# Two-layer graph attention and expert FFN on one core: weight halves prepared inside the first attention, the opening reordered, x1 formed channel-major and the router logits taken from it on four column groups

## The edit

- Weights: each piece is loaded raw, split into both halves by VectorE, and stored as f16 to two DRAM scratch tensors during steps 26 to 77 of the first attention (one piece a step, two in the last twelve), in a part of xc that is not used yet. The halves are loaded from there behind the second attention. The splits in and behind the decoder are gone.
- Opening: f1 comes as two more columns of the Xw product for each tile and one 104-row transpose instead of 16 matmuls; the Xw stores go in between steps 5 and 11; of the first layer norm's tiles GpSimd takes one in four instead of one in two.
- Decoder: the elu of the first product lacks its "- 1" (one VectorE operation less a unit); a shift of the decoder bias makes up for it.
- x1: ScalarE applies the last batch norm, VectorE adds a channel-major x, TensorE transposes, ScalarE copies to x1, VectorE takes the statistics tile by tile.
- Logits: matmuls of the centred router weights (padded to 32 columns) with x1 channel-major, on four column groups, then 7 transposes and a multiplication by 1/std; the normalised rows are made by ScalarE beside it.

```diff
@@ the weight split @@
+        def pieces_at(g):
+            pieces = []
+            if T <= g < 3 * T - (PIECES - 2 * T):
+                pieces = [g - T]
+            elif 3 * T - (PIECES - 2 * T) <= g < 3 * T:
+                n = 2 * T - (PIECES - 2 * T) + 2 * (g - 3 * T + (PIECES - 2 * T))
+                pieces = [n, n + 1]
+            return pieces
...
+            def split_weights(n):
+                raw_w, _, high, low = w_halves(n)
+                dve.wait_ge(w_raw[n % WRING], 16 * (n // WRING + 1))
+                if n >= WRING:
+                    dve.wait_ge(w_kept[n % WRING], 16 * (n // WRING))
+                nc.vector.tensor_scalar(high, raw_w, W_SCALE, None, ALU.mult).then_inc(w_high, 1)
+                dve.wait_ge(w_high, n + 1)
+                nc.vector.scalar_tensor_tensor(low, raw_w, W_SCALE, high, ALU.mult, ALU.subtract).then_inc(w_split, 1)
...
                     apply_mask(first_slot(gp * T + t), t)
+                    for n in pieces_at(gp * T + t):
+                        split_weights(n)
@@ SyncE, first attention @@
-            for t0, t1 in zip(ends, ends[1:]):
-                sp.wait_ge(xw_copied, t1)
-                sp.dma_start(xw_dram.rearrange("(t p) f -> p t f", p=P)[:, t0:t1, :],
-                             xw_tm[:, t0:t1, :]).then_inc(xw_stored, 16)
-            sp.wait_ge(xw_stored, 64)
             for g in range(STEPS):
                 if g % 2 == 0:
                     keep(g)
+                if 4 <= g < 12 and g % 2:
+                    t0, t1 = ends[g // 2 - 2:g // 2]
+                    sp.dma_start(xw_dram.rearrange("(t p) f -> p t f", p=P)[:, t0:t1, :],
+                                 xw_tm[:, t0:t1, :]).then_inc(xw_stored, 16)
...
+                for n in pieces_at(g):
+                    sp.wait_ge(w_split, n + 1)
+                    sp.dma_start(w_source(n)[1], w_halves(n)[1]).then_inc(w_kept[n % WRING], 16)
+                    if n + WRING < PIECES:
+                        load_raw(n + WRING)
+                if g == T - 2:
+                    sp.wait_ge(stage_copied, T)
+                    for n in range(WRING):
+                        load_raw(n)
@@ SyncE, behind the second attention @@
             sp.wait_ge(xc_ready, 2 * PASSES + NB * PASSES)
-            sp.dma_start(x1[:, :, :], x_tm).then_inc(res_loaded, 16)
...
+            load_w1(6)
+            load_w1(7)
+            sp.wait_ge(h_done, 3 * UNITS)
+            for e in (3, 4, 5):
+                load_w2(e)
+            sp.wait_ge(x1t_done, KT * BN_PARTS)
+            for e in (2, 3, 4, 5):
                 load_w1(e)
+            sp.wait_ge(x1_done, T)
+            sp.dma_start(out[0:NP, :].rearrange("(t p) f -> p t f", p=P), x1[:, :, :]).then_inc(out_written, 16)
+            sp.dma_start(out[NP:NP + P, :], x1[:, 0, :]).then_inc(out_written, 16)
+            sp.wait_ge(lgt_done, 1)
+            load_w2(6)
+            load_w2(7)
+            sp.wait_ge(xn_done, T)
+            sp.dma_start(xn_dram[0:NP, :].rearrange("(t p) f -> p t f", p=P), ptm).then_inc(xn_stored, 16)
...
@@ TensorE, opening @@
-            for b in range(BLOCKS):
-                if b >= 4:
-                    pe.wait_ge(f1_copied, b - 3)
-                for k in range(KT):
-                    last = nc.tensor.matmul(ps[0:H, b % 4, 0:BLK], wv[:, k, 0:H], buf_e[:, k, b * BLK:(b + 1) * BLK],
-                                            start=(k == 0), stop=(k == KT - 1))
-                last.then_inc(f1_done, 1)
+            pe.wait_ge(xw_copied, T)
+            nc.tensor.transpose(ps[0:T * H, 0, 0:P], f1_tok, ident[:, :]).then_inc(f1_done, 1)
@@ ScalarE, behind the decoder (the w1 and w2 high halves are gone) @@
+            for c in range(BN_PARTS):
+                cols = slice(c * BN_COLS, (c + 1) * BN_COLS)
+                for k in range(KT):
+                    nc.scalar.activation(xc[:, k, cols], xc[:, k, cols], ACT.Identity, scale=bnsc[:, k, 2:3],
+                                         bias=bnsc[:, k, 3:4]).then_inc(bn_scaled, 1)
+            for t in range(T):
+                act.wait_ge(ot_done, t + 1)
+                nc.scalar.activation(x1[:, t, :], ps[:, t % 6, 0:F], ACT.Copy).then_inc(x1_done, 1)
...
+            nc.scalar.activation(lgt[:, 0:512], ps[:, 6, :], ACT.Copy).then_inc(lgt_copied, 1)
+            nc.scalar.activation(lgt[:, 512:GT * P], ps[:, 7, 0:GT * P - 512], ACT.Copy).then_inc(lgt_copied, 1)
...
+                nc.scalar.activation(ptm[:, t, :], x1[:, t, :], ACT.Identity, scale=rstd[:, t:t + 1],
+                                     bias=mv[:, t, 0:1]).then_inc(xn_done, 1)
@@ VectorE, behind the decoder (the low halves and the normalisation are gone) @@
+                    dve.wait_ge(bn_scaled, KT * c + k + 1)
+                    nc.vector.tensor_tensor(xc[:, k, cols], xc[:, k, cols], xt_cm[:, k, cols], ALU.add).then_inc(x1t_done, 1)
+            second_stats(6)
@@ TensorE, logits @@
-            for t in range(T):
-                for k in range(KT):
-                    last = nc.tensor.matmul(ps[:, 7, t * E:(t + 1) * E], buf_e[:, k, t * P:(t + 1) * P], wg_sb[:, k, :],
-                                            start=(k == 0), stop=(k == KT - 1))
+            for j0, j1 in ((0, 4), (4, GT)):
+                for k in range(KT):
+                    for g in range(GROUPS):
+                        n0, n1 = (g * GT + j0) * P, min((g * GT + j1) * P, NP)
+                        last = nc.tensor.matmul(ps[g * EP:(g + 1) * EP, 6 + j0 // 4, 0:n1 - n0], wg_sb[:, k, :], xc[:, k, n0:n1],
+                                                start=(k == 0), stop=(k == KT - 1))
```

More of the change, by code:

```diff
@@ L48 @@
 FIRST = 2
-W2_EARLY = 12
+PIECES = 2 * E * WG
+WRING = 3
 PACKED = XRING + 2
@@ L52 @@
 CHUNK = 4
+EP = 32
+GROUPS = P // EP
+GT = -(-T // GROUPS)
 W_SCALE = 64.0
@@ L69, with build @@
 MAKE_SLOTS = (0, 2, 3)
-def build(nc, x, adj_t, w, wt, v, vec, emw_t, dmw_t, wg, bg, w1, b1, w2, b2, out):
+def build(nc, x, x_t, adj_t, w, wt, v, vec, emw_t, dmw_t, wg, bg, w1, b1, w2, b2, out):
     xw_dram = nc.dram_tensor("xw_scratch", [NP, F], F32, kind="Internal").ap()
@@ L225, in build @@
         x1_done = sem("x1_done")
-        ln2_done = sem("ln2_done")
-        tr2_done = sem("tr2_done")
-        tr2_copied = sem("tr2_copied")
+        wg_summed = sem("wg_summed")
+        wg_centred = sem("wg_centred")
+        bn_ready = sem("bn_ready")
+        bn_scaled = sem("bn_scaled")
+        x1t_done = sem("x1t_done")
+        shift_ready = sem("shift_ready")
+        xn_done = sem("xn_done")
+        lgt_done = sem("lgt_done")
+        lgt_copied = sem("lgt_copied")
         lg_done = sem("lg_done")
@@ L244, in build @@
         out_written = sem("out_written")
[L245 to L251, removed]
+        w_raw = [sem(f"w_raw{i}") for i in range(WRING)]
+        w_high = sem("w_high")
+        w_split = sem("w_split")
+        w_kept = [sem(f"w_kept{i}") for i in range(WRING)]
+        w1_loaded = sem("w1_loaded")
+        w2_loaded = sem("w2_loaded")
         b1_scaled = sem("b1_scaled")
@@ L308, in build @@
         wvb = invb[:, 0:2 * P].rearrange("p (h c) -> p h c", h=2)
-        f1row = raw[0:H, :, :].rearrange("p a n -> p (a n)")
+        xt_cm = f1b[:, :, :, :].rearrange("p a h n -> p a (h n)")
+        lgt = buf_e[:, 0, 0:GT * P]
+        f1_tok = raw[:, 1, E * F * 3 // 2 - HALF:E * F * 3 // 2 - HALF + T * H]
+        f1_rows = raw[0:T * H, 1, HALF - P:HALF]
         x_tm = x.rearrange("(t p) f -> p t f", p=P)
@@ L347, in applied, with w_source, w_halves @@
             return KT * (n * BN_PARTS + -(-nodes // BN_COLS))
[L349 to L355, removed]
+        def w_source(n):
+            e, g = n // WG % E, n % WG
+            if n < E * WG:
+                k, f = g * GRAN // FF, g * GRAN % FF
+                return w1[e, k * P:(k + 1) * P, f:f + GRAN].rearrange("p (t f) -> p t f", f=F), w1_dram[e, :, g, :]
+            return w2[e, 2 * g * P:2 * (g + 1) * P, :].rearrange("(t p) f -> p t f", p=P), w2_dram[e, :, g, :]
+        def pieces_at(g):
[6 more added lines that the diff above has]
+            return pieces
+        def w_halves(n):
+            raw_w = xc[:, 0, HALF + n % WRING * GRAN:HALF + (n % WRING + 1) * GRAN].rearrange("p (t f) -> p t f", f=F)
+            both_w = xc[:, 1, HALF + n % WRING * GRAN:HALF + (n % WRING + 1) * GRAN].bitcast(F16)
+            if n < E * WG:
+                parts = both_w.rearrange("p (a t f) -> p a t f", a=2, f=F)
+                return raw_w, both_w, parts[:, 0, :, :], parts[:, 1, :, :]
+            parts = both_w.rearrange("p (t a f) -> p t a f", a=2, f=F)
+            return raw_w, both_w, parts[:, :, 0, :], parts[:, :, 1, :]
         def inverse_by(gp):
@@ L476, in _, with load_w2 @@
                     load_inverse(k // T + 1)
+            sp.wait_ge(tanh_done, 2 * STEPS + STEPS)
+            sp.dma_start(xt_cm, x_t.rearrange("(k p) n -> p k n", p=P)).then_inc(res_loaded, 16)
             sp.wait_ge(masked, STEPS + STEPS // 2)
```

(159 more changed lines are left out.)

109 lines of the change are left out of this document (46 added, 63 removed).

## The computation

```python
# x (3327, 256), adj (3327, 3327) of 0/1; N is padded to 3328 = 26 tiles of 128 in the kernel
x = x + gnn(layernorm(x), adj)
x = x + moe_ffn(layernorm(x))

def gnn(X):                                   # 4 heads of 64
    Xw = einsum('hnd,hde->hne', Xh, W)
    att = masked_softmax(sigmoid(f1[:, :, None] + f2[:, None, :]), adj)
    Xn = batchnorm(att @ Xw)                  # first attention
    emb = batchnorm(elu(Xn @ We.T + be) + Xn) # encoder
    Y = elu((att @ emb) @ W.T)                # second attention, same att
    return batchnorm(elu(Y @ Wd.T + bd) + Y)  # decoder

def moe_ffn(x):                               # 8 experts, top 2, d_ff 1024
    logits = x @ Wg + bg
    ...                                       # softmax, top 2, renormalise
    y_e = relu(x @ W1[e] + b1[e]) @ W2[e] + b2[e]
```

## Where the time went without the edit

| what | value |
|---|---|
| median of 3 runs | 1704.55 us (1700.81 to 1705.38) |
| the profiled execution: time, span | 1701.35 us, 1699.6 us |
| busy share PE, DVE, ACT, POOL | 86%, 61%, 69%, 18% |
| one attention step: 2 tanh (L641), 1 exp (L647), 1 mask (L889), mean ns | 2 x 1668, 2961, 3624 |
| first attention ends, second begins, second ends, expert matmuls begin (chain) | 709.8, 797.1, 1117.8, 1303.0 us |

### Its profile

How to read it: one execution, slowest core, us unless ns; L and a number is a source line. 1 busy time by engine, 2 the same in 40 slices (tenths; PEclk the granted TensorE clock), 3 DMA queues, 4 the chain that set the end, 5 groups by cost and what they waited for, 6 DMA issues and landing times.

```text
span 1699.6 us, 23328 instructions
## 1 busy us (share of the span) xinstructions
PE 1454.4 (86%) x8017; PEld 839.4 (49%) x8018; DVE 1040.4 (61%) x1131; ACT 1178.5 (69%) x900; POOL 300.7 (18%) x276
## 2 busy tenths in 40 slices
PE   6959989998999999754999999976627999999996
PEld 4425445554555455333333333333626677777774
DVE  6726576767666776492565656579886454454543
ACT  4649999999999999446999999955541222222221
POOL 4121001110000100000000000000042455555543
PEclk9979999999999999876999999998658999999999
DMA  6994338996534486527889998870730222222221
GB/s 114 148 231 142 161 129 242 189 217 174 209 131 173 153 204 166 151 92 255 317 303 326 312 347 306 304 277 4 266 99 23 39 37 43 43 37 40 42 41 23
DMA packets 130274, 276.61 MB, mean 163 GB/s; under 512 B 64953, under 2 KB 110137, under 8 KB 116893
## 3 DMA queue, kind: packets, MB, share of 16 engines
q1 hardware_dynamic: 108098, 243.52, 40.1%
q0 software_dynamic: 21552, 31.96, 15.9%
q10 hardware_dynamic: 560, 0.27, 0.1%
HBM read 206.84 MB, written 110.35 MB: 187 GB/s over the span
## 4 chain that ended last, share of the span: by engine, by line
ACT 41%; PE 32%; DVE 11%; issue 7%; DMA 6%; SPq 2%; POOL 1%; DVEq 0%; POOLq 0%; ACTq 0%
ACT ring L647 21%; ACT ring L641 18%; PE ps L1428 10%; PE ps L1440 9%; PE ps L1286 5%; PE ps L1311 3%; DMA stage<-xw_scratch 2%; DMA xw_scratch<-xc 1%; PE ps L1380 1%; DVE ring L1007 1%; DVE bnst L978 1%; DVE ring L889 1%; POOL ring L521 1%; DMA w1p<-in_w 1%; DVE hb L1169 1%
## 5 line engine op out<-in xcount | busy, mean ns | idle before, releaser
L889 DVE TENSOR_TENSOR ring<-ring,mask 128x3328 f32<-128x3328 f32 x156 | 564.6, 3624 | 374.5 <-ACT ring L647 374.5
L1286 PE MATMUL ps<-ring,stage 128*128 128x416 f32 x1664 | 602.0, 523 | 47.0 <-DVE ring L889 46.9
L641 ACT ACTIVATE ring<-f1b,f2h 128x1664 f32<-128x1664 f32 x312 | 506.2, 1668 | 59.7 <-DMA e_scratch<-ring 33.1
L1286 PEld LDWEIGHTS ps<-ring,stage 128*128 128x128 f32 x1664 | 320.2, 194 | 328.8 <-issue 263.4
L647 ACT ACTIVATE ring<-ring 128x3328 f32<-128x3328 f32 x156 | 462.0, 2961 | 0.1
L1311 PE MATMUL ps<-ring,stage 128*64 128x416 f32 x1664 | 306.3, 522 | 37.9 <-DMA stage<-xw_scratch 29.2
L1440 PE MATMUL ps<-w2p,hp 128*128 x944 | 303.0, 326 | 0.8 <-DVE hp L1177 0.8
L1428 PE MATMUL ps<-xtp,w1p 128*128 128x128 f16 x2832 | 290.9, 221 | 10.2 <-DVE hb L1169 4.4
L1428 PEld LDWEIGHTS ps<-xtp,w1p 128*128 x2832 | 229.2, 98 | 78.4 <-issue 21.1
L1311 PEld LDWEIGHTS ps<-ring,stage 128*64 128x64 f32 x1664 | 121.6, 138 | 222.2 <-issue 183.2
L791 ACT ACTIVATE ysb<-ps,gate_of 128x256 f32<-128x256 f32 x59 | 28.0, 475 | 246.9 <-PE ps L1440 238.0
(11 more groups left out here) (161 smaller groups left out, 901.8 us busy)
## 6 DMA issues: line engine op xcount, KB each, us to landing
e_scratch<-ring SPq DMA_DIRECT2D x52, 1664.0 KB, 6.4
ring<-e_scratch SPq DMA_DIRECT2D x52, 1664.0 KB, 7.3
mask<-in_adj_t POOLq DMA_DIRECT2D x65, 208.0 KB, 7.4
f1b<-f_scratch SPq DMA_DIRECT2D x7, 1664.0 KB, 9.7
stage<-xw_scratch SPq DMA_DIRECT2D x182, 64.0 KB, 3.5
w1p<-in_w SPq DMA_DIRECT2D x8, 1024.0 KB, 14.3
w2p<-in_w SPq DMA_DIRECT2D x8, 1024.0 KB, 9.8
raw<-inv_scratch SPq DMA_DIRECT2D x8, 416.0 KB, 15.2
```

The source lines that it names most:

```text
L641: nc.scalar.activation(slot[:, h * HALF:(h + 1) * HALF], f1b[:, gp % 2, h, :], ACT.Tanh, bias=f2h[:, t * H + (gp % 2) * 2 + h:t * H + (gp ...
L889: nc.vector.tensor_tensor(slot.rearrange("p (h n) -> p h n", h=2), slot.rearrange("p (h n) -> p h n", h=2), mask[:, t:t + 1, :].to_broadca ...
L1286: mm = nc.tensor.matmul(ps[:, h * NB + b, 0:BLK], stage[:, s, h * D:h * D + P], first_slot(g)[:, h * HALF + b * BLK:h * HALF + (b + 1) * BLK],
```

## Timing with the edit

Change in run time: -4.9%.

The changed kernel takes 1619.95 us (median of 4 runs, 1617.31 to 1623.19) against 1704.96 us (4 runs, 1700.81 to 1705.38): ratio 0.9507, 95% interval 0.9481 to 0.9534. Forecast were 1628 us and a range of 1602 to 1662. The profiled execution has a span of 1620.3 us, 79.3 us less than the one before.

| stretch | before | after | less |
|---|---|---|---|
| start to the last product of the first attention | 709.8 | 690.6 | 19.2 |
| to the first product of the second attention | 87.3 | 87.2 | 0.1 |
| to the last collected block of the second attention | 321.3 | 322.5 | -1.2 |
| decoder, to the first application of its batch norm | 60.9 | 40.2 | 20.7 |
| x1, layer norm, logits: to VectorE's first logits operation | 55.4 | 22.6 | 32.8 |

What follows compares the result with a forecast made beforehand. It took the chain to be touched in the opening, where ScalarE lacks free ring slots, and in the 184 us between second attention and expert matmuls. 25 - 3 + 11 + 29 + 14 = 76 us less gave 1628 us, range 1602 to 1662.

Steps and rivals of the forecast that it cites:

- Splits off the decoder: Behind the second attention: without the splits, their waits and one operation a unit, about 11 us less.
- x1 and logits: Stretch after the decoder: statistics overlap copies, the normalise-transpose-copy pass leaves the path, 19.8 us of logits become about 6: 29 us less.
- Slots and lists: From 1237 to 1303 us: GpSimd's 28.55 us largely go and small VectorE operations stretched beside them shorten: about 14 us less.
- The opening and the pieces: Opening: about 25 of 38 us gained by one transpose and an earlier tile store; first attention: weight pieces hidden except 3 us.
- strongest rival: First attention: 32 MB more DMA makes VectorE wait 1.6 us or more on 52 steps; expert rows delayed; 1715 us; slower 0.03.

## Looking back

### Why the prediction was right

The kernel became 79.3 us shorter in the trace (85.0 us by the medians) where 76 were forecast. The main cause, shown by the runs and traces: 61.2 of these 79.3 us (20.7 + 32.8 + 8.1 - 0.4) came between the end of the second attention and the end, because work that had stood on the path there left it: the weight splits on the one hand, the second pass of normalising and transposing and the old logits matmuls on the other. The splits alone, left out of the kernel before, make it 33.2 us faster (1669.8 us against 1703.0). The remaining 18.1 us came from the opening, net of what was given back. The sum is better than its terms, and that part is luck: against the forecast the decoder brought 9.7 us more, x1 and the logits 3.8 more, the slots 5.9 less, the opening and the first attention 3.9 less.

- **Splits off the decoder (forecast 11 us, measured 20.7).** The direction was right, the size too small. The kernel before with nothing but its weight splits left out needs 44.7 us instead of 60.9 for the decoder: 16.2 us are the splits. In the kernel before the chain from 1118 us on shows what I counted too low, above all the wait for the first weights and the pieces between the units (the run gives only their sum):

```profile
1118.89 14.07 DMA w1p<-in_w
1132.98 0.64 ACT w1p L710
1133.64 0.69 DVE w1p L1001
```

  After the change the chain is TensorE alone from 1103.8 to 1130.6 us, matmul behind matmul:

```profile
1103.82 3.06 PE ps L1416 x8
1106.88 1.40 PE ps L1412 x4
```

  Another 4.5 us (44.7 to 40.2) belong to the rest of the change, to which the one operation less a unit may add; no run took them apart.

- **x1 and logits (forecast 29 us, measured 32.8).** Right. Without the splits this stretch stayed at 55.9 us, so what shortened it to 22.6 is the new way to the logits and not the absence of the splits. From the first application of the batch norm to 1/std it takes 19.9 us instead of 24.7, with the statistics now behind the copies tile by tile (no run took this part alone); from 1/std to the logits 2.7 us instead of 30.7, since no normalised tiles have to be made and transposed first and the 19.8 us of 8-column matmuls, each behind a weight load of 128 columns, are gone. The four column groups are 5.6 us of that: with all of the new matmuls on one group they took 11.36 us instead of 3.21. The Trainium skill, "TensorE: Matmul & The Clock Gate", part 3 on packing small matmuls, states that matmuls whose outputs lie in different groups of 32 partitions run at the same time, with 2.38 times the speed for three groups; the runs here agree and show 3.5 times for four (11.36 / 3.21).

- **Slots and lists (forecast 14 us, measured 8.1).** The forecast was that GpSimd's splits stretch VectorE's small operations. That mechanism is shown, though wide operations were stretched as well: with the splits left out the stretch takes 54.3 us instead of 68.4, 14 us less, VectorE's same 188 operations in it take 41.5 us instead of 56.4, and an 8-element copy takes 172 ns instead of 1112. The Trainium skill, "SBUF — State Buffer", section "SBUF: two separate sides", says that VectorE and GpSimd share one pair of ports as an exclusive lock for a whole instruction, where the VectorE operation has two inputs in SBUF or runs in a two-port mode; the trace agrees, for the stretched 8-element operations (1002 to 1136 ns) last about as long as one of GpSimd's subtractions (1215 ns). What the forecast missed is that about 6 us are given back (54.3 to 60.3): the normalised rows are now made behind the logits, on ScalarE, and VectorE waits for their store. The chain after the change:

```profile
1170.07 9.34 ACT ring L795 x19
...
1179.84 10.99 DMA expert_input_scratch<-ring
1190.86 0.69 DVE col_hot L1196
```

  The wait itself is 4.8 us in the list of waits. Loads of expert weights go out ahead of this store on the same queue; how much of its 11.0 us is due to them no run shows.

- **The opening and the pieces (forecast 25 us gained and 3 given back, measured 39.5 and 18.8).** The net sum was close, 20.7 us of lead at the last exp against 22, but both of its terms were mis-sized, and that the errors cancelled was luck. I reckoned that the mask loads and the Xw bytes would still slow the first tile store; in fact ScalarE was 39.5 us ahead at step 6. Of these, 24.0 go when the Xw stores are put back ahead of the first tile store; the other 15.5 stay and belong to the rest of the opening. And I took the first attention to run on at ScalarE's pace afterwards; in fact ScalarE waited four more times, and 18.8 us of lead were lost. Two parts of this loss can be told apart. The last two waits, 6.2 us of lead, go when the weight pieces are left out: the pieces cost about 6 us (4 to 7 in three traces), not 3, by waits for tile stores that go out between their transfers. It was not VectorE that they held, as the forecast's strongest rival had it (1.6 us or more on each of 52 steps): VectorE waited 43.7 us for raw pieces in all, 0.8 us a step, and ScalarE's lead stood still for most of these steps. The other 12.6 us are a wait of about 6 us near 127 us and one of 6.6 us near 248 us, and both stay without any piece; with the Xw stores put back, so that step 6 starts 24 us later, neither appears, pieces and all. So they belong to the early start or to the new place of the Xw stores between steps 5 and 11; that run undoes both at once, and none parts them. The first of the two is shown by the chain: TensorE waits (14.1 us, in three waits) for copies that stand in GpSimd's queue behind waits for mask loads. The second is a tile store that goes out late at the change of pass; what delays it is not settled, though the SyncE queue that issues it also waits for TensorE between the stores.

So of the 24 us that the order of the stores gained at step 6 only 7.6 reached the end of the first attention (the kernel takes 1626.8 us with the old order and 1620.0 with the new).

### What to carry to other kernels

Where splits or conversions of weights stand between two dependent stages, look for an earlier stage with slack on the same engine, and reckon its DMA as well as its instructions: here 1.1 us of VectorE in a step fitted, the transfers cost about 6 us. A lead gained at the start of a long pipelined stage is worth only what the slowest of its later users can keep up with, so take it from the end of the stage and not from its first wait. For a product with few output columns make the few columns the weights and spread the outputs over the column groups: here 104 records of 8 columns, each behind a load of 128 columns (298 ns), took 19.8 us, and 32 records with loads of 32 columns (110 ns) took 3.2 us on four groups and 11.4 us on one.

### What was not expected of the hardware

The order of the matmuls did not matter for the overlap of column groups: with two (four records) in a row on the same group the 32 records took 3.24 us, with the groups in turn 3.21, on one group alone 11.36, all at a granted clock of 1.00. The trace gives each record about the same length in all three cases (598 ns for 512 columns), so the overlap is seen only in the starts and in the sum, not in the length of a record.
